# Attention scores contracted over 32 partitions per head group, on separate row groups of TensorE, in place of a 128-partition contraction with zeroed rows

## What was changed

The spread keys keep one partition block per head group: K0 and K1 hold 308 columns per key set where they held 1,232, and partition block g of 32 holds the keys of group g's four heads. The factors for the spreading (hm_own) are made once by DVE from hm. Each score matmul takes the 32 partitions of its group from queries and keys; the two of a pair (token-major) and the four of a piece (key-major) then stand on different row groups of the array. With a mask, both mask matmuls of a pair come ahead of both score matmuls. POOL writes a quarter of the columns it wrote. The top-32 buffers of layer 2, which lay over K1, get a buffer of their own.

```diff
--- before.py
+++ after.py
@@ -204,6 +204,7 @@
     w.row_no = sb("row_no", [P, NB * NT + UNROLL + 1])
     w.no_row = sb("no_row", [P, RW])
     w.hm = sb("hm", [P, 2, NH])
+    w.hm_own = sb("hm_own", [P, 2, HG])
     w.sel2 = sb("sel2", [S, 2, PAIRS2])
     w.sel1 = w.sel2[:, 0, 0:PAIRS1]
     w.pm1 = sb("pm1", [P, len(CUT1), GW])
@@ -245,9 +246,10 @@
     w.k1T = sb("k1T", [P, 2, S])
     w.v0 = sb("v0", [S, NB, P])
     w.v1 = sb("v1", [S, 2, P])
-    w.K0 = sb("K0", [P, 2, NH * S])
+    w.K0 = sb("K0", [P, 2, PAIRS1])
     w.V0 = sb("V0", [P, NB, NG, len(CUT1), GW])
-    w.K1 = sb("K1", [P, 2, NG, 2, HG, S])
+    w.K1 = sb("K1", [P, 2, 2, HG, S])
+    w.topk = sb("topk", [P, 3 * NB * NT * S + 2 * NT * RW])
     w.V1 = sb("V1", [P, 2, NG, len(CUT2), GW])
 
     w.shifted = sb("shifted", [P, 2, NT * NH * S])
@@ -296,6 +298,7 @@
     w.wg_scaled = sem("wg_scaled")
     w.exponent_set = sem("exponent_set")
     w.setup_done = sem("setup_done")
+    w.own_heads = sem("own_heads")
     w.outputs1 = [sem(f"outputs1_{k}") for k in range(NB)]
     w.outputs3 = [sem(f"outputs3_{k}") for k in range(NB)]
     w.result = sem("result")
@@ -306,7 +309,7 @@
     w.live = w.g1[:, 4:7]
     w.tile_rows = w.qT[:, 0:2].rearrange("p k n -> p (k n)")[:, 0:UNROLL * RW].rearrange("p (t d) -> p t d", d=RW)
     w.tile_y, w.tile_rowsT = tile4(w.qT[:, 2]), w.xnT[:, 0]
-    idle = w.K1[:, :, :, :, :, :].rearrange("p k g c h j -> p (k g c h j)")
+    idle = w.topk
     n = NB * NT * S
 
     w.rows2 = idle[:, 3 * n:3 * n + 2 * NT * RW].rearrange("p (k t d) -> p k t d", k=2, t=NT)
@@ -500,11 +503,12 @@
             u = (k * NT + t) * 2 + half
             pair = (2 * half, 2 * half + 1)
             self.claim(*pair)
+            if masked:
+                for g in pair:
+                    pe.matmul(w.pa[:, g, 0:PAIRS1], w.identb[:, :], bcast(w.maskb[:, t, :], 1, HG), start=True, stop=False)
             for g in pair:
-                bank = w.pa[:, g, 0:PAIRS1]
-                if masked:
-                    pe.matmul(bank, w.identb[:, :], bcast(w.maskb[:, t, :], 1, HG), start=True, stop=False)
-                mm = pe.matmul(bank, qT[:, t * P:(t + 1) * P], w.K0[:, k % 2, g * PAIRS1:(g + 1) * PAIRS1],
+                own = slice(g * GW, (g + 1) * GW)
+                mm = pe.matmul(w.pa[:, g, 0:PAIRS1], qT[own, t * P:(t + 1) * P], w.K0[own, k % 2, :],
                                start=not masked, stop=True)
             mm.then_inc(s.score_full, 1)
             self.read_by(s.score_used, u + 1, *pair)
@@ -874,8 +878,8 @@
 
     def spread(self, out, kT, which):
 
-        hm = self.w.hm[:, which, :]
-        return self.pool.tensor_tensor(out.rearrange("p (h j) -> p h j", j=S), bcast(kT, 1, NH), bcast(hm, 2, S), ALU.mult)
+        hm = self.w.hm_own[:, which, :]
+        return self.pool.tensor_tensor(out.rearrange("p (h j) -> p h j", j=S), bcast(kT, 1, HG), bcast(hm, 2, S), ALU.mult)
 
 
 
@@ -998,7 +1002,8 @@
             for g in range(NG):
                 u = (k * nc2 + i) * NG + g
                 q.claim(g)
-                pe.matmul(w.pa[0:n, g, :], w.K1[:, k % 2, g].rearrange("p c h j -> p (c h j)")[:, c:c + n], w.qT[:, k],
+                own = slice(g * GW, (g + 1) * GW)
+                pe.matmul(w.pa[0:n, g, :], w.K1[own, k % 2].rearrange("p c h j -> p (c h j)")[:, c:c + n], w.qT[own, k],
                           start=True, stop=True).then_inc(s.att_full, 1)
                 q.read_by(s.att_exped, u + 1, g)
 
@@ -1170,6 +1175,8 @@
         g.rstd_x(k, s.xn0_ready)
 
     def spread0(k):
+        if k == 0:
+            pool.wait_ge(w.own_heads, 1)
         pool.wait_ge(s.ta_out, filled(ORDER_A, FILLS_A, "P1", k))
         g.spread(w.K0[:, k % 2], w.k0T[:, k, :], 0).then_inc(s.keys_ready, 1)
 
@@ -1199,8 +1206,7 @@
         if k >= 2:
             pool.wait_ge(s.att_full, len(CUT2) * NG * (k - 1))
         for c in range(2):
-            pool.tensor_tensor(w.K1[:, k % 2, :, c], bcast(w.k1T[:, c, :], 1, NH).rearrange("p (g h) j -> p g h j", g=NG),
-                               bcast(w.hm[:, 1, :].rearrange("p (g h) -> p g h", g=NG), 3, S), ALU.mult).then_inc(s.keys1_ready, 1)
+            g.spread(w.K1[:, k % 2, c].rearrange("p h j -> p (h j)"), w.k1T[:, c, :], 1).then_inc(s.keys1_ready, 1)
 
     def bias1(k, piece):
         if piece:
@@ -1232,6 +1238,8 @@
             return
         if k == 0:
             dve.wait_ge(w.loaded_ctx, 16 * N_CTX)
+            dve.tensor_reduce(w.hm_own[:, :, :], w.hm[:, :, :].rearrange("p w (g h) -> p w h g", g=NG), AX.X,
+                              ALU.add).then_inc(w.own_heads, 1)
         d.take_td()
         d.td_done(dve.tensor_tensor(w.v0[:, k, :], w.td[0:S, 0:P], row(w, "v0")[0:S], ALU.add))
         dve.sem_inc(s.v_ready, 1)
```

## The program it belongs to

```python
# layer 0: softmax over keys, additive mask; layer 3 the same without mask and with raw ctx as keys
scores = einsum('bhnd,bhmd->bhnm', Q, K) / sqrt(8);  attn = softmax(scores, axis=-1)
out = einsum('bhnm,bhmd->bhnd', attn, V)
# layer 1: two key sets of 77, softmax over the QUERIES (axis=1 of (heads*B, 512, 154))
K_ = concatenate([split(K1p), split(K2p)], axis=1)
scores = einsum('bqd,bkd->bqk', Q_, K_) / sqrt(128);  A = softmax(scores, axis=1)
out = Q_ + einsum('bqk,bkd->bqd', A, V_)
# every layer
x = x + tanh(g_xattn[i]) * attention(layernorm(x));  x = x + tanh(g_ffn[i]) * experts(layernorm(x))
```

## Where the time went without the edit

| | |
|---|---|
| median of 3 executions | 885.98 us (884.52 to 886.09) |
| profiled execution, span | 892.1 us |
| busy: PE, weight loads, DVE | 677.2 us (76%), 425.8 (48%), 617.7 (69%) |
| busy: ACT, POOL | 300.6 us (34%), 214.5 (24%) |
| chain that ended last | DVE 39%, PE 39%, issue 6%, POOL 4%, ACT 4% |
| of it, key-major scores (L1001) | 5% of the span |
| of it, token-major scores (L507) | 4% of the span |
| stretch of layer 1's attention, 200 to 390 us | PE busy 161.9 us, DVE 132.6, ACT 81.0 |
| mean granted clock there | 0.91 (200 to 300 us), 0.94 (300 to 390 us) |

### Its profile

The page is one execution under the profiler, slowest core; times in us unless marked ns, Lnnn a source line. Parts: engine busy times, 40 slices in busy tenths (PEclk is TensorE's granted clock), DMA queues, the critical chain, the costliest instruction groups (busy, mean ns, idle before and its releaser), DMA issues.

```text
span 892.1 us, 12363 instructions
## 1 busy us (share of the span) xinstructions
PE 677.2 (76%) x3521; PEld 425.8 (48%) x3521; DVE 617.7 (69%) x1965; ACT 300.6 (34%) x695; POOL 214.5 (24%) x225
## 2 busy tenths in 40 slices
PE   3798877888788898857599456678787893299990
PEld 2455453553332433225499324445454553299980
DVE  4737686867686476876455776788978867467673
ACT  4131222235324354432277142114131251134332
POOL 4021001202022122112334521110112037333441
PEclk9998989899979889975599756699898995599995
DMA  8999999100000000000112510000000001111215
GB/s 281 236 166 150 168 171 155 17 0 1 0 2 24 1 0 13 1 0 12 43 54 65 208 67 0 0 1 1 0 2 0 3 22 45 51 45 50 64 54 165
DMA packets 70359, 52.17 MB, mean 58 GB/s; under 512 B 5248, under 2 KB 67644, under 8 KB 70057
## 3 DMA queue, kind: packets, MB, share of 16 engines
q1 hardware_dynamic: 66729, 44.26, 26.7%
q0 software_dynamic: 3584, 7.37, 2.5%
HBM read 22.07 MB, written 29.55 MB: 58 GB/s over the span
## 4 chain that ended last, share of the span: by engine, by line
DVE 39%; PE 39%; issue 6%; POOL 4%; ACT 4%; DMA 3%; DVEq 2%; SPq 2%; POOLq 0%; ACTq 0%
DVE x L671 10%; PE pa L1833 6%; PE pa L1001 5%; PE pa L524 4%; PE py L539 4%; PE pa L507 4%; DVE shifted L697 3%; DVE g L695 3%; PE py L1842 3%; DVE nmax L1331 3%; DVE bn_st L607 3%; PE td L482 3%; POOL rows L872 2%; DVE xnT L706 2%; PE py L1012 2%
## 5 line engine op out<-in xcount | busy, mean ns | idle before, releaser
L671 DVE SCALAR_TENSOR_TENSOR x<-pa,gate,x 128x128 f32<-128x128 f32 x256 | 89.7, 350 | 25.0 <-PE pa L561 16.2
L857 POOL TENSOR_TENSOR rstd_x<-var,mhalf 128x4 f32<-128x4 f32 x32 | 32.7, 1021 | 286.1 <-DVE var L614 286.1
L814 ACT ACTIVATE xn_rows<-x,shift_x,rstd_x 128x128 f32<-128x128 f32 x128 | 52.6, 484 | 113.2 <-POOL shift_x L859 113.2
L1697 POOL DMA_INDIRECT outputs<-qT,dest x64 | 63.8, 997 | 108.9 <-DVE dest L1780 94.3
L1833 PE MATMUL pa<-xnT,shifted 128*128 128x128 f32 x672 | 87.2, 286 | 1.5 <-ACT xnT L1794 1.5
L1833 PEld LDWEIGHTS pa<-xnT,shifted 128*128 128x128 f32 x672 | 83.3, 202 | 2.3 <-DVE shifted L1737 1.2
L1001 PE MATMUL pa<-qT,K 128*128 128x512 f32 (+1 forms) x160 | 78.9, 631 | 6.3 <-DVE x L671 5.5
L1126 ACT ACTIVATE prob<-pa,nmax 128x512 f32<-128x512 f32 (+1 forms) x80 | 54.6, 686 | 63.9 <-DVE nmax L1331 62.4
L1331 DVE TENSOR_REDUCE nmax<-pa 128x1 f32<-128x512 f32 (+1 forms) x80 | 53.7, 687 | 25.2 <-PE pa L1001 24.6
L561 PE MATMUL pa<-W,xnT 128*128 128x512 f32 x128 | 66.2, 654 | 4.9 <-DVE x L671 3.6
L831 ACT ACTIVATE prob<-pa 128x512 f32<-128x512 f32 (+1 forms) x96 | 49.0, 599 | 41.8 <-PE pa L524 41.7
(11 more groups left out here) (225 smaller groups left out, 1172.2 us busy)
## 6 DMA issues: line engine op xcount, KB each, us to landing
rows<-no_row SPq DMA_DIRECT2D x2, 10320.0 KB, 113.8
qT<-rows SPq DMA_DIRECT2D x80, 64.5 KB
big<-in_big SPq DMA_DIRECT2D x1, 4288.0 KB, 14.3
big<-in_big SPq DMA_DIRECT2D x1, 4112.0 KB, 14.4
prob<-outputs SPq DMA_DIRECT2D x12, 256.0 KB, 4.6
x<-in_x SPq DMA_DIRECT2D x4, 256.0 KB, 6.4
W<-in_W SPq DMA_DIRECT2D x2, 512.0 KB, 3.5
outputs<-qT,dest POOLq DMA_INDIRECT x64, 2.3
```

Of the source, the lines that this page charges most:

```text
L671: ins = dve.scalar_tensor_tensor(w.x[:, k, t, :], w.pa[:, u % 4, j * P:(j + 1) * P], gate[:, t, e:e + 1], w.x[:, k, t, :], ALU.mult, ALU.add)
L1697: pool.indirect_dma_start(w.outputs[:, :], bass.IndirectOffsetOnAxis(ap=w.dest[:, j:j + 1], axis=0), w.tile_y[:, j, :], None).then_inc(s.y ...
```

## Forecast, written ahead of the run

PE and DVE were taken to share the critical chain, 39% each. Key-major scores, token-major scores and POOL's spreading were to save 14, 8 and 1 us: 886 - 14 - 8 - 1 = 863 us, 8 in 10 between 846 and 877.

## Measured

The kernel now needs 4.1% more time.

The change made the kernel slower: 924.05 us (median of 4, 923.51 to 926.14) against 886.04 us before, ratio 1.0412, interval 1.0365 to 1.0458. The forecast was 863 us.

A forecast was written before the change was run, and what follows sets the result against it.

The forecast's parts named there:

- The overlap: Key-major scores: if row groups overlap as column groups do, four score matmuls take about 1.0 us, 2.6 us less.
- The piece of layer 1: Key-major scores: new cycle 1.0 + 3.2 + 1.05 = 5.25 us against 5.86, 0.6 us a piece, 14 us taken in all.
- The clock: Whole kernel: the sum had no term for a changed clock and let it stay at 0.91.
- 23 us of gain: Whole kernel: 14 us from key-major scores, 8 from token-major scores and 1 from POOL's spreading, 886 to 863 us.
- 8 and 14 us of gain: Token-major scores 8 us (half of L507's 36 us goes, DVE takes back about half); key-major scores 14 us.
- The switches: Slower case: no overlap, about 170 whole/split switches at 0.13 us, 22 us, half on the path, 897 us; slower 0.07.
- The range: Whole kernel's time: 8 in 10 between 846 and 877 us.

## Review

### Why the prediction was wrong

The main cause: score matmuls that contract over 32 partitions, on part of the rows of the array, leave TensorE at 1.2 GHz, and let it fall there from 2.4 GHz, even while PE has no idle moment. With the contraction set back to all 128 partitions and every other part of the change kept (which leaves out the separation of the heads), the kernel took 882.38 us at a mean granted clock of 0.857 to 0.873; with the split it took 924.05 us at 0.762 to 0.767. With all scores on a single row group (which leaves out twelve of the sixteen heads), so that PE had as much to do as before, it took 998.88 us at 0.744 in the profiled execution. In that kernel the clock went from 1.00 (435 to 436 us) to 0.50 (437 to 438 us) amid 25 us without a gap on PE.

**The overlap.** The prediction took it that four matmuls on separate row groups run together, as four on column groups do, 1.0 us in place of 3.64. Right at 2.4 GHz with four banks open: 1.11 us. The Trainium skill, TensorE: Matmul & The Clock Gate, section "Measured speedup vs the span model", has 3.07 times for four row tiles of 512 columns; here it is 3.64 / 1.11, 3.3 times.

**The piece of layer 1.** Forecast: 5.25 us a piece in place of 5.86, because DVE takes over. Measured in the one cycle that ran undisturbed at 2.4 GHz: 5.49 us (1.11 of scores, 3.33 of DVE, 1.05 of values). The mechanism was right there and the gain of a piece was 0.37 instead of 0.6 us. But the step assumed two things that hold only there. One is that the four banks open together. PE timeline of the changed kernel, start us, us, and instructions, two to a matmul:

```profile
223.72 7.28 PE L1006 MATMUL pa<-qT,K 32*128 32x512 f32 x12 [1.07 <-DVE x L675]
230.93 3.31 PE L1017 MATMUL py<-prob,vs 128*32 128x512 f32 x8
234.17 1.14 PE L1006 MATMUL pa<-qT,K 32*128 32x512 f32 x8
```

The six matmuls of the first row take 7.28 us, 1.2 us each, since each waits until DVE or ACT is done with its own bank and the clock is at 1.2 GHz; overlapping helps little there. The values behind them (eight instructions, 3.31 us) take 1.05 us for each four at 2.4 GHz. The four scores after them, with all banks open and the clock up, take 1.14 us. In all, the key-major scores kept PE busy for 50.6 us, where twenty pieces at 1.14 would be 23. Second, the clock: a later piece, with its scores at 1.2 GHz (2.06 us), repeats after 6.89 us, a full microsecond more than the 5.86 of before.

**The clock: the step that failed.** The sum took every duration from rows at 2.4 GHz and let the clock stay at 0.91. It is 0.74 and 0.76 in layer 1's attention. The first eight masked pairs start 1.95 us apart in the changed kernel, with PE busy all the time and at the durations of 1.2 GHz; DVE needs 1.6 us for such a pair and so waited for PE where PE had waited for DVE. Before, the clock rose within 3 us of the first mask of these pairs (31.46 us; from 33.95 on the durations are those of 2.4 GHz). The slow clock then reaches into what the change did not touch, expert matmuls, transposes and values: their busy time rose by 10.6, 7.6 and 15.5 us, 33.7 us in sum of PE's busy time, not all of it on the critical path, beside the 23 us of gain that were forecast.

**Which part cost what.** With only the token-major scores split the kernel took 907.69 us, with only the key-major ones 900.46, over 886.64 before: 21 and 14 us slower. The forecast had counted 8 and 14 us of gain for them.

**Not the cause of the loss: too little work.** With the scores read as bfloat16 on the whole array, in the same small array time (which leaves out the separation of the heads and the precision), the kernel took 874.56 us, faster than before. Its mean clock was 0.814, so lighter work does lower the clock in layer 1's attention (0.82 and 0.79 in its two windows); that is a part of the fall there that the runs don't separate further. But it cost no time on balance: PE was busy for only 66 of 100 us there. What this leaves of the forecast is that removing the array time, with the fall of the clock that comes with it, is worth some 12 us against the kernel before (8 against the 882.38 us above), not 23.

**The switches: no loss at 2.4 GHz, a part of it at 1.2.** The prediction's way to the slower side was that each change between whole and split array drains PE for 0.13 us while the groups don't overlap; they do overlap. But the switches are real. A masked pair at 2.4 GHz starts 1.09 us after the one before when it is split and 0.82 us when the same array time is spent on the whole array, so at most 0.13 to 0.14 us a switch. The Trainium skill, TensorEngine Tiling (Array Packing), section "Key Properties", says that a change of the tiling mode drains TensorE; these rows agree. At that clock 1.09 us is still less than the 1.31 us of a pair before. At 1.2 GHz it is 1.95 us for the split pair and 1.52 us on the whole array, some 0.2 us a switch. DVE takes a pair every 1.54 us where nothing holds it up. So at the slow clock PE keeps up with DVE where the array is not split, and falls 0.4 us behind in each pair where it is. Without the slow clock the pairs lose nothing; with it, the switches are what they lose by.

**The range.** It ended at 877 us. Nothing in it stood for the clock, although the page before showed slices at 0.5 to 0.7, which meant that this kernel's clock moves. When a forecast rests on PE doing the same in less time, the clock belongs among its terms.

### What to carry to other kernels

Row groups make four small contractions run in the time of one, but a stretch of them does not bring TensorE to 2.4 GHz here or keep it there, and the neighbours pay; at 1.2 GHz a change between whole and split array also costs more, some 0.2 us. Before splitting a contraction, ask how much of the stretch runs on part of the rows and whether the waits let the groups start together; where the array's zeroed rows cost little on the critical path, leave them. The first thing to read in the profile after is the granted clock by windows, beside the durations of matmuls that were not changed.

### What was not expected of the hardware

The clock did not follow PE's busy time. From 176 to 192 us PE was busy for 16.00 of 16.00 us and granted 0.50. In the bfloat16 kernel it idled between the pairs and came up to 2.4 GHz. The Trainium skill, TensorE: Matmul & The Clock Gate, section "What's actually happening", ties the clock to how busy PE has been lately; these rows show that busy time alone doesn't tell it, and the measurement decides.

A whole-array float32 matmul added ahead of each split pair did not bring the clock up: 25 us without a gap stayed at 1.2 GHz. But a later stretch of the same kernel that began at 2.4 GHz stayed there from 86 to 101 us, where without the added matmul the clock fell. The kernel took 950.86 us, 43 more than without the added matmul.

The granted clock reads 1.00 in the first 50 us of these profiles, also where the durations are those of 1.2 GHz (a pair of scores, four instructions, in 1.40 us, against 0.79 later on; with the added matmul still so at 55 us). Early in a span the durations have to be read instead, and the mean clocks of whole spans given here are somewhat too high.
